# A fused four-layer kernel: feed-forward activations transposed in fp32 with the rounding constant taken off in the copy out of PSUM, and two weight matrices loaded earlier

**Profiler page.** The page is one execution under the profiler, slowest core; times in us unless marked ns, Lnnn a source line. Parts: engine busy times, 40 slices in busy tenths (PEclk is TensorE's granted clock), DMA queues, the critical chain, the costliest instruction groups (busy, mean ns, idle before and its releaser), DMA issues. The chain is left out here.

```text
span 680.0 us, 13541 instructions
## 1 busy us (share of the span) xinstructions
PE 492.7 (72%) x4367; PEld 362.9 (53%) x4429; DVE 416.0 (61%) x1087; ACT 288.1 (42%) x720; POOL 339.0 (50%) x445
## 2 busy tenths in 40 slices
PE   2979939996766667624755531599999999999930
PEld 2837626672333333323644421488888888888710
DVE  4334726998999999557767754254455555455427
ACT  0334435863566665565444210254444444444400
POOL 3439654773777766842426576034443333343420
PEclk9989959987688788868657755599999999999975
DMA  7916231420111221020001013411111111111029
GB/s 257 140 64 202 94 108 37 128 79 1 61 63 64 78 77 64 31 62 19 31 24 62 32 64 118 147 42 49 48 51 53 54 52 49 48 48 33 26 71 330
DMA packets 51012, 52.04 MB, mean 77 GB/s; under 512 B 21792, under 2 KB 39456, under 8 KB 50816
## 3 DMA queue, kind: packets, MB, share of 16 engines
q1 hardware_dynamic: 43168, 36.93, 18.6%
q0 software_dynamic: 3408, 9.34, 3.9%
q10 hardware_dynamic: 4368, 4.90, 2.1%
HBM read 38.54 MB, written 12.62 MB: 75 GB/s over the span
## 5 line engine op out<-in xcount | busy, mean ns | idle before, releaser
L1660 ACT ACTIVATE region<-ehp,aux 128x128 f32<-128x128 f32 x312 | 89.0, 368 | 117.9 <-PE ehp L1603 117.7
L1675 POOL CAST vaug<-region 128x512 bf16<-128x512 f32 x78 | 48.4, 620 | 136.3 <-ACT region L1660 136.3
L1603 PE MATMUL ehp<-aux,w1hi 128*128 128x128 bf16 x1248 | 111.1, 221 | 0.5 <-issue 0.5
L1603 PE MATMUL ehp<-aux,w1lo 128*128 128x128 bf16 x624 | 108.8, 221 | 0.0
L1603 PEld LDWEIGHTS ehp<-aux,w1hi 128*128 x1248 | 99.0, 99 | 5.3 <-issue 0.7
L1616 PE MATMUL eyp<-w2pair,vaug 128*128 x275 | 93.3, 379 | 0.0
L1619 PE MATMUL eyp<-w2pair,vaug 128*128 x312 | 78.7, 273 | 1.9
L1719 DVE TENSOR_TENSOR aux<-eyp,wstage 128x256 f32<-128x256 f32 x39 | 16.6, 425 | 75.2 <-PE eyp L1616 75.2
L1603 PEld LDWEIGHTS ehp<-aux,w1lo 128*128 x624 | 61.8, 99 | 0.0
L1712 DVE TENSOR_TENSOR vaug<-region,vaug 128x512 bf16<-128x512 f32 x78 | 50.2, 683 | 1.0 <-POOL vaug L1675 1.0
L772 ACT ACTIVATE w2pair<-argp,w2pair 128x128 f32<-128x128 f32 x128 | 36.3, 369 | 27.1 <-PE argp L592 26.9
(11 more groups left out here) (270 smaller groups left out, 1122.2 us busy)
## 6 DMA issues: line engine op xcount, KB each, us to landing
wstage<-in_wall SPq DMA_DIRECT2D x64, 256.0 KB, 2.7
aux<-row_buf SPq DMA_DIRECT2D x39, 129.0 KB, 2.1
x_all<-in_x SPq DMA_DIRECT2D x4, 512.0 KB, 8.6
w2pair<-in_ctxT ACTq DMA_DIRECT2D x2, 1024.0 KB, 11.3
vaug<-in_ctx SPq DMA_DIRECT2D x16, 128.0 KB, 3.9
aux<-in_ctxT SPq DMA_DIRECT2D x8, 256.0 KB, 2.8
out_x<-x_all SPq DMA_DIRECT2D x8, 256.0 KB, 5.2
w2pair<-in_w1T SPq DMA_DIRECT2D x2, 512.0 KB, 4.7
```

The lines of the kernel that those rows point to most:

```text
L1603: last = pe.matmul(hp[:, j % 2, f, :], w1(cc * NF + f, part), xT[:, j % 2, cc, xpart, :], start=(cc == 0 and n == 0), stop=(cc == NC - 1 a ...
L1660: last = act.activation(hf[:, j % 2, f * BLK:(f + 1) * BLK], hp[:, j % 2, f, :], ACT.Gelu, bias=b1T[:, bass.ds(e * NF + f, 1)])
L1675: pool.tensor_copy(hhi[:, j % 3, n], hf[:, j % 2, n]).then_inc(hi_done, 1)
```

**Old kernel.**

| | us |
|---|---|
| time, median of 3 runs (lowest, highest) | 691.76 (685.53, 692.74) |
| the profiled execution's own time | 681.8 |
| its span | 680.0 |
| busy in the span: PE, DVE, POOL, ACT | 492.7, 416.0, 339.0, 288.1 |

**Computes.**

```python
x = x + mlstm_attention(layernorm(x), ctx)          # layer 1
x = x + ffn(layernorm(x))                           # layer 2
x = x + causal_attention(layernorm(x), ctx)         # layer 3
x = x + mixture_of_experts(layernorm(x))            # layer 4

def act_quant(x):
    scale = 127.0 / clip(max(abs(x), axis=-1), 1e-05)
    return clip(round(x * scale), -128.0, 127.0) / scale
def weight_quant(w):
    scale = 1.0 / clip(mean(abs(w)), 1e-05)
    return clip(round(w * scale), -1.0, 1.0) / scale
def bitlinear(x, w, b):
    return act_quant(rmsnorm(x)) @ weight_quant(w).T + b
def ffn(x):                                          # w1: 1024 x 256, w2: 256 x 1024
    return bitlinear(gelu(bitlinear(x, w1, b1)), w2, b2)
```

**Modification.** The feed-forward's values are no longer brought back to integers before they are transposed: x times scale plus the constant stays in fp32, PE transposes it in fp32 against the fp32 identity, and the copy out of PSUM subtracts the constant and casts to bf16. With this the engines change: the rounding of the first values goes to ACT (`first_rounded`, in place in `xc`), the first copy to DVE (`first_copied`), the second copy stays on ACT with a bias of minus the constant; `first_integers` and `second_integers` are gone from DVE. The fp32 transposes need twice the PSUM (`t2p` takes half of the banks of `hp`), so `hp` has one buffer, and first_product(i) waits for hidden(i-1). `r2` is no longer a power on POOL but DVE's reciprocal of the root. hb is read by PE, so hidden(i) also waits for the transposes of tile i-2.

In SP's queue the last three raw quarters now stand behind the second batch's pieces, and the two biases behind the third's and fourth's.

```diff
-            hp = flat(scp[:, :, :]).rearrange("p (u f) -> p u f", u=2)
-            tqp = argp[:, 0, :].bitcast(BF16)[:, 0:D].rearrange("p (c t) -> p c t", c=NC)
-            t2p = argp[:, 1, :].bitcast(BF16).rearrange("p (f t) -> p f t", f=NF0)
+            hp = flat(scp[:, 0:2, :])
+            tqp = argp[:, 0, 0:D].rearrange("p (c t) -> p c t", c=NC)
+            t2p = flat(scp[:, 2:4, :]).rearrange("p (f t) -> p f t", f=NF0)
...
-                        if b in (0, 1):
-                            sp.dma_start(raw[b], A["w1T"][b * P:(b + 1) * P, :]).then_inc(raw_in, 16)
-                        if b in (2, 3):
...
+                        for q in ((0,), (1, 2, 3))[b] if b < 2 else ():
+                            src = A[("w1T", "w2T")[q // 2]]
...
-                        if b == 4:
+                        if b == 2:
                             sp.dma_start(b1bc, A["b1"].partition_broadcast(P)).then_inc(bias_in, 16)
-                        if b == 5:
+                        if b == 3:
...
-                            last = pe.transpose(tqp[:, cc, :], qb[:, i % 2, cc * P:(cc + 1) * P], identb[:, :])
+                            last = pe.transpose(tqp[:, cc, :], xc[:, i % NXC, cc * P:(cc + 1) * P], ident[:, :])
...
-                        if i >= 2:
-                            pe.wait_ge(hb_ready, i - 1)
+                        if i:
+                            pe.wait_ge(hb_ready, i)
...
-                            last = pe.transpose(t2p[:, f, :], q2b[:, i % 2, f * P:(f + 1) * P], identb[:, :])
+                            last = pe.transpose(t2p[:, f, :], hb[:, i % 2, f * P:(f + 1) * P], ident[:, :])
...
+                    def first_rounded(i):
+                        act.wait_ge(k1_ready, i + 1)
+                        act.activation(xc[:, i % NXC], xc[:, i % NXC], ACT.Identity, bias=magic[:, 0:1], scale=col(k1, i)).then_inc(t1_ready, 1)
...
-                        act.activation(q2T[:, i % 2], t2p[:, :, :], ACT.Copy).then_inc(q2t_ready, 1)
+                        act.activation(q2T[:, i % 2], t2p, ACT.Identity, bias=magic[:, 1:2]).then_inc(q2t_ready, 1)
...
-                        pool.tensor_tensor(col(r2, i), col(ms, i), mhalf[:, 0:1], ALU.pow).then_inc(r2_ready, 1)
...
-                        chain(dve.tensor_scalar(xc[:, i % NXC], xc[:, i % NXC], col(k1, i), MAGIC, ALU.mult, ALU.add))
-                        dve.tensor_scalar(qb[:, i % 2], xc[:, i % NXC], MAGIC, None, ALU.subtract).then_inc(q_ready, 1)
+                            dve.wait_ge(h_ready, i - 1)
+                        dve.tensor_scalar(qTb[:, i % 2], tqp, MAGIC, None, ALU.subtract).then_inc(qt_ready, 1)
...
+                        if i >= 2:
+                            dve.wait_ge(tq2_ready, i - 1)
+                        dve.scalar_tensor_tensor(hb[:, i % 2], hp, col(s1, i), b1bc, ALU.mult, ALU.add).then_inc(hb_ready, 1)
-                    def second_integers(i):
...
+                        chain(dve.reciprocal(col(r2, i), col(root2, i)))
```

More of the change, by code:

```diff
@@ L547, in _ @@
                             load_piece(sp, b + 1, k)
-                        if b in (0, 1):
-                            sp.dma_start(raw[b], A["w1T"][b * P:(b + 1) * P, :]).then_inc(raw_in, 16)
-                        if b in (2, 3):
-                            sp.dma_start(raw[b].rearrange("p (c f) -> p c f", c=NF0 // 2),
-                                         A["w2T"][(b - 2) * F0 // 2:(b - 1) * F0 // 2, :].rearrange("(c p) f -> p c f", p=P)).then_inc(raw_in, 16)
-                        if b == 4:
+                        for q in ((0,), (1, 2, 3))[b] if b < 2 else ():
+                            src = A[("w1T", "w2T")[q // 2]]
+                            if q < 2:
+                                sp.dma_start(raw[q], src[q * P:(q + 1) * P, :]).then_inc(raw_in, 16)
+                            else:
+                                sp.dma_start(raw[q].rearrange("p (c f) -> p c f", c=NF0 // 2),
+                                             src[(q - 2) * F0 // 2:(q - 1) * F0 // 2, :].rearrange("(c p) f -> p c f", p=P)).then_inc(raw_in, 16)
+                        if b == 2:
                             sp.dma_start(b1bc, A["b1"].partition_broadcast(P)).then_inc(bias_in, 16)
-                        if b == 5:
+                        if b == 3:
                             sp.dma_start(b2bc, A["b2"].partition_broadcast(P)).then_inc(bias_in, 16)
@@ L636, in first_product @@
                         pe.wait_ge(qt_ready, i + 1)
-                        if i >= 2:
-                            pe.wait_ge(hb_ready, i - 1)
+                        if i:
+                            pe.wait_ge(hb_ready, i)
                         for half in range(2):
                             for cc in range(NC):
-                                last = pe.matmul(hp[:, i % 2, half * 512:(half + 1) * 512], qTb[:, i % 2, cc, :],
+                                last = pe.matmul(hp[:, half * 512:(half + 1) * 512], qTb[:, i % 2, cc, :],
                                                  w1q[:, cc, half * 512:(half + 1) * 512], start=(cc == 0), stop=(cc == NC - 1))
@@ L735, in centred @@
                         if i >= NXC:
-                            act.wait_ge(q_ready, i - NXC + 1)
+                            act.wait_ge(tq_ready, i - NXC + 1)
                         act.activation(xc[:, i % NXC], x_all[:, i], ACT.Identity, bias=nmean[:, i:i + 1]).then_inc(xc_ready, 1)
[L739 to L743, removed]
+                    def first_rounded(i):
+                        act.wait_ge(k1_ready, i + 1)
+                        act.activation(xc[:, i % NXC], xc[:, i % NXC], ACT.Identity, bias=magic[:, 0:1], scale=col(k1, i)).then_inc(t1_ready, 1)
                     def gelu(i):
@@ L749, in gelu @@
                         if i >= 2:
-                            act.wait_ge(tq2_ready, i - 1)
+                            act.wait_ge(ssq_ready, i - 1)
                         if i >= NR:
                             act.wait_ge(root_ready, i - NR + 1)
-                        act.activation(q2b[:, i % 2], hb[:, i % 2], ACT.Square, accum_out=col(ssq2, i)).then_inc(ssq_ready, 1)
+                        act.activation(junk[:, i % 2], hb[:, i % 2], ACT.Square, accum_out=col(ssq2, i)).then_inc(ssq_ready, 1)
                     def second_copied(i):
@@ L790, in _ @@
                     squares(B - 1)
-                    first_copied(0)
-                    first_copied(1)
+                    first_rounded(0)
+                    first_rounded(1)
                     roots(B - 1)
@@ L796, in _ @@
                             gelu(j)
+                        if j + 2 < NT:
+                            first_rounded(j + 2)
                         if j >= 1:
@@ L1047, in _ @@
                             second_scale(j)
+                        if j + 2 < NT:
+                            first_copied(j + 2)
         space = Space(aux, wstage[:, :], region)
```

40 lines of the change are left out of this document (14 added, 26 removed).

**Forecast.** ACT's 12.6 us wait bounds the attention, DVE the feed-forward tile: attention -15.2, steady tiles -17.9, first three -2.4, last two -1.0, low clock +4, so 681.8 becomes 649.3; 8 carried over gives 657, range 643 to 670.

**Effect.** Faster: a run takes 6.6% less time than it did.

The changed kernel takes 643.71 us (median of 4 runs, 642.95 to 644.34), before takes 688.64 beside it (4 runs, 685.37 to 692.74). The ratio is 0.9344, 95% interval 0.9277 to 0.9411. The profiled execution of the changed kernel took 644.34 with a span of 642.6, against 681.8 and 680.0.

The account below looks back on a forecast made before the run.

Parts of the forecast that it names:

- Both limits: In the attention, ACT's 12.6 us wait for the fourth raw quarter; in the feed-forward, DVE setting the 7.53 us tile.
- my 0.35: DVE's new copy out of PSUM: 0.35 us from start to start, or 1.2 if it had to wait for POOL.
- Four passes for fp32: PE's fp32 transposes by the skill's page: 0.215 us each at the high clock, against 0.12 from the rows.
- The term for the stall: Attention: the raw loads issued earlier gain 15.2 us, 12.6 the wait and 2.6 the slow PE behind it.
- I carry 8 over: Whole kernel: 8 us added to the profiled forecast of 649.3 because before's timed runs lay above its profiled execution.
- the sum: Whole kernel: all terms total -32.5 us, from 681.8 to 649.3 for an execution like the profiled one.
- The low clock, +4: Feed-forward: two spells of PE at the low clock, charged 2 us each, 4 us in all.
- 5.77 and added 0.13: Feed-forward tile: POOL's round at 5.77 us, taken as 5.9 in case ACT's high came late.
- eleven at 1.63: Feed-forward: eleven steady tiles go from 7.53 to 5.9 us each, gaining 17.9 us.
- The first three: Feed-forward: the first three tiles, where POOL has its row scales, gain about 0.8 us each, 2.4 in all.
- the last two: Feed-forward: the last two tiles gain 0.52 us each, 1.0 in all.
- Tail: Tail: L977 gone but dearer transposes, 0 us in all.

Follow-up runs that it names:

- changed_again: The changed kernel measured once more, unchanged: 640.68 us, ratio 0.9372.
- power_on_pool: The changed kernel with the power for r2 back on POOL: 649.59 us, ratio 0.9477.
- The halves: The kernel before with only SP's new load order (665.23 us), and the changed kernel with SP's old load order (660.57 us).
- loads_alone: The kernel before with SP's new load order and nothing else changed: 665.23 us, ratio 0.9706.
- before_again: The kernel before measured once more, unchanged: 688.34 us, ratio 1.003.
- stall_kept_warm: The kernel before with 42 unread filler products on PE inside ACT's 12.6 us wait, which stays: 678.0 us, ratio 0.9915.
- transposes_twice: The changed kernel with the eight fp32 transposes of each tile done twice: 644.22 us, ratio 0.9413.
- rounding_on_dve: The changed kernel with the rounding of the first values back on DVE: 651.86 us, ratio 0.9528.
- bias_moved_one_table: The changed kernel with POOL's next bias moved between root and rounding product, and row-scale tables made in two groups, not three: 637.95 us, ratio 0.9346.

**Why the prediction was right, and where its sizes were off.**

*Right.* The range held, by 0.7 us, and changed_again's 640.68 lies below it; that much was luck. The mechanisms were not. Both limits were as read: a transfer that ACT waited for, and DVE in the tile. The wait went whole, no other late step took its place, and unit 16 followed unit 12 by 10.96 (11.35 forecast). POOL's round became the bound (power_on_pool), with DVE waiting 0.37 to 0.50 for its root. Eight transposes took 1.04, the rounding on ACT 0.59. The copy out of PSUM took 0.43, 0.34 from start to start, and not 1.2. That my 0.35 met it was luck too: I had it from L956, and L956 takes 0.45 from start to start in the trace of before (219.63 to 220.08). Four passes for fp32 (the Trainium skill, FP8 and Floating Point Precision, "TensorE Precision Notes") did not show: 0.12 apiece, also when they were doubled. The halves add up by stages.

*The term for the stall was too small against the timed runs.* "12.6 the wait and 2.6 the slow PE behind it" is right for the profiled execution, 15.7 in loads_alone. But the slow PE behind it costs anything from some 3 us to 10 (before_again, stall_kept_warm), and more than half of the timed executions of before are of the dear kind. Against the median the loads are worth 22.8.

*The step that failed is "I carry 8 over".* The median of before lies above its profiled execution because of just that spell (stall_kept_warm takes the upper group away), and the change removes it. The changed kernel's four runs lie within 1.4 us of each other, around its profiled execution. With nothing carried over, the sum gives 649.3, 6 us from the result, and not 13.

*The low clock, +4, was worth about 0.4.* There was one spell, between 160 and 170 us, in the tiles that are long for other reasons:

```profile
160.00:170.00 10.00, 7.17 (x36) 3.93 (x35) 8.28 (x22) 6.38 (x11) 8.09 (x12) 0.83 0.31 103
170.00:200.00 30.00, 24.69 (x151) 14.66 (x153) 26.02 (x70) 27.76 (x43) 25.34 (x33) 1.00 0.28 89
```

In the spell the second transposes end late and ACT waits for them:

```profile
168.30 1.11 ACT L758 ACTIVATE region<-scp,magic 128x1024 bf16<-128x1024 f32 x1 [1.63 <-PE scp L651]
```

The steps of POOL there are 6.80 and 5.97. In transposes_twice, where the clock stayed at 1.00 over the same two, they are 6.70 and 5.68 with more for PE to do.

*The tile was 5.67, not 5.9.* I had POOL's round at 5.77 and added 0.13 in case high came late, but L222 never waited in a steady tile. And the pair of L222 shrank from 2.38 to 2.28. L968, which no longer stands beside it, is not the cause: the pair takes 2.38 also in the last two tiles of before, which have no L968 (279.05 in the earlier trace rows), and 2.28 in rounding_on_dve, where L958 stands beside it. L977 is gone in all the kernels with 2.28 and present in all with 2.38; that it is the cause was not tested. Nine steady steps gained 1.86 each, 16.7 (I had eleven at 1.63, 17.9, one of them too many). The first three gained 3.4 and not 2.4, the last two 1.3 and not 1.0.

*Missed: the tile of the tables.* I counted it as steady. It went from 8.09 to 6.94, a gain of 1.15. Together these make 22.6 for the stage, where the forecast had 21.3 less the 4 for the clock.

*Tail:* 0 was forecast, and 1.2 were given back in the stages behind, which differ by 2.3 between two executions of the changed kernel. So this says nothing against the 0.

**What to carry to other kernels.**

A wait in a stage where PE is near the bound can cost more than its length, here 3 to 10 us more, and by an amount that differs between executions; where the median lies above the profiled execution, ask whether the change removes the reason before carrying the difference over. When one engine is relieved, write the next one's round as a ring (who hands what to whom, and where it idles meanwhile), since work put into that idle spot is free until the next engine is the bound: here 0.73 us of work went there, and the tile got 0.3 to 0.4 shorter. Look at small instructions too: on POOL a power of 1, 4, 8 and 12 columns took 0.55, 1.01, 1.64 and 2.29 us, and on DVE a TENSOR_SCALAR of 4 elements that stood beside POOL's long instruction took 1.20.

**What I had not expected of the hardware.**

- After the same wait of 12.6 us, with PE then busy nearly throughout, the granted clock came back to 1.00 about 9 us after PE's next product in one execution (96.3 to 105.2) and about 23 us after it in another (96.6 to 119.2). With products that nothing reads in the wait, it dipped to a mean of 0.62 for 4 us and was back at 1.00 within the wait.
- DVE's TENSOR_SCALARs on a few elements from SBUF can end with the instruction that POOL has under way, like those on 256. Beside L222 one of two elements took 1.08 us (L946 in bias_moved_one_table), of four 0.37 and 1.20 (L949, L950), of eight 1.23 (L950, at tile 4), of twelve 0.80 and 1.20. Those of one element beside the same L222 took 0.20, and the RECIPROCALs of four and twelve 0.18 and 0.23. So from two elements on it isn't the amount of data that sets the time. No run varies the width by itself.
- POOL's pair of L222 took 2.38 us in every steady tile with L977 on DVE and 2.28 in the kernels without it. L977's 0.69 reach into the start of L222 (219.03 to 219.72, L222 from 219.47). The cause was not tested.
